# VectorE's cosine product of the second head earlier in its order, and ScalarE converts the output weights

### What is the reference?

```python
def dequant(x, qw, scales):
    return x @ ((qw.astype(jnp.float32) - 8.0) * jnp.repeat(scales, 128, axis=0))
q = dequant(h, qw_q, scales_q)     # 32 heads of 128
k = dequant(h, qw_k, scales_k)     # 8 heads
v = dequant(h, qw_v, scales_v)
q = q * cos + rotate_half(q) * sin # k likewise
attn = softmax(where(causal, q @ k.T / sqrt(128), min))
x = x + dequant(attn @ v, qw_o, scales_o)
```

### Which lines change?

VectorE now makes the cosine product of head 1, between its additions of units 7 and 8, and GpSimd makes those of heads 0, 2 and 3. The weight conversions of steps 4, 8, ... 28 go to ScalarE, at four places of its order: after the exponential, after the last copy of the queries, after the second rescale of the values, and at the end of the step. Those of step 0 stay on VectorE. A column of constants holds the -8.

```diff
@@ gpsimd, sine_q
-                elif h >= POOL_COSINES:
-                    pool.wait_ge(q_cos_dve, REP + (REP - POOL_COSINES) * (n - 1) + h - POOL_COSINES + 1)
+                elif h == DVE_HEAD:
+                    pool.wait_ge(q_cos_dve, REP + n)
                 else:
-                    pool.wait_ge(q_cos, POOL_COSINES * (n - 1) + h + 1)
+                    pool.wait_ge(q_cos, (REP - 1) * (n - 1) + h + (h < DVE_HEAD))
@@ gpsimd, body
-                    if h < POOL_COSINES:
+                    if h != DVE_HEAD:
                         cosine_q(n + 1, h)
                     sine_q(n + 1, h)
@@ scalar
+            def take_wo(n, h):
+                act.wait_ge(wo_in, 16 * (n // BLOCKS + 1))
+                act.wait_ge(out_done, PARTS * (n - 1) + KT * (h + 1))
+                sl = slice(h * HID, (h + 1) * HID)
+                nc.scalar.activation(wo[:, sl], wo_land[:, sl].bitcast(I32), ACT.Identity,
+                                     bias=con[:, ZERO:ZERO + 1]).then_inc(wo_ready, 1)
@@ scalar, body
+                new_wo = n and n % BLOCKS == 0
...
                 exps(n)
+                if new_wo:
+                    take_wo(n, 0)
...
                 take_q(n + 1, 3)
+                if new_wo:
+                    take_wo(n, 1)
                 for kt in range(KT - 1):
                     if k:
                         rescale_k(n + 2, kt)
                     rescale_v(n + 1, kt)
+                    if new_wo and kt == 1:
+                        take_wo(n, 2)
...
                 context_hi(n)
+                if new_wo:
+                    take_wo(n, 3)
@@ vector, body
                         add_out(p, p // BLOCKS, p % BLOCKS, u // KT, (u % KT,))
-                        if u % KT == KT - 1 and n % BLOCKS == 0:
-                            take_wo(n // BLOCKS, u // KT)
...
                 turn_probs(n)
-                add(6, 7, 8)
+                add(6, 7)
                 if n + 1 < STEPS:
-                    add(9)
-                    for h in range(POOL_COSINES, REP):
-                        cosine_q(n + 1, h)
-                    add(10, 11, 12, 13, 14, 15)
+                    cosine_q(n + 1, DVE_HEAD)
+                add(8)
+                if n + 1 < STEPS:
+                    add(9, 10, 11, 12, 13, 14, 15)
                     context_lo(n)
```

More of the change, by code:

```diff
@@ L50 @@
 PARTS = REP * KT
-POOL_COSINES = 3
-COS, SIN, LIM, IDN, BDG, BD32, ID32, NSIN, CON_N = 0, 32, 64, 96, 224, 228, 232, 264, 296
+DVE_HEAD = 1
+COS, SIN, LIM, IDN, BDG, BD32, ID32, NSIN, ZERO, CON_N = 0, 32, 64, 96, 224, 228, 232, 264, 296, 297
 def build(nc, a, out):
@@ L1306, in constants @@
     con[:, NSIN:NSIN + SEQ] = -con[:, SIN:SIN + SEQ]
+    con[:, ZERO] = -ZERO_POINT
     big = np.finfo(np.float32)
```

### What did one profiled run look like?

One profiled execution on the slowest core, in us unless ns is written; L12 is line 12 of the kernel. 1 busy time (PEld: TensorE's weight loads), 2 busy tenths in 40 slices (PEclk: granted clock), 3 DMA queues, 4 the chain that ended last, 5 costly groups with the idle time before them and its releaser, 6 DMA issues.

```text
span 958.9 us, 18209 instructions
## 1 busy us (share of the span) xinstructions
PE 903.1 (94%) x6779; PEld 680.2 (71%) x6779; DVE 692.4 (72%) x1016; ACT 654.2 (68%) x1088; POOL 584.8 (61%) x476
## 2 busy tenths in 40 slices
PE   6998799999999999999999999999999998789997
PEld 2335477777777777777777777777777776557776
DVE  1643378898879888987888888888878988653332
ACT  2338677877887787778877777777788786344441
POOL 0304777787687777777777777777777666411221
PEclk9998999999999999999999999999999999999999
DMA  8861121212121213112121212021211104002222
GB/s 318 345 256 33 23 67 24 78 34 67 23 77 34 68 33 89 37 53 68 44 67 24 78 34 67 23 78 34 68 33 24 23 23 135 37 23 66 87 87 66
DMA packets 34115, 68.29 MB, mean 71 GB/s; under 512 B 4929, under 2 KB 14153, under 8 KB 30578
## 3 DMA queue, kind: packets, MB, share of 16 engines
q1 hardware_dynamic: 34034, 67.22, 22.8%
HBM read 46.23 MB, written 4.19 MB: 53 GB/s over the span
## 4 chain that ended last, share of the span: by engine, by line
PE 80%; issue 8%; DVE 6%; POOL 3%; ACT 2%; DMA 1%; SPq 0%; DVEq 0%; ACTq 0%; POOLq 0%
PE bank L1056 16%; PE bank L1057 15%; PE bank L1099 11%; PE bank L1100 10%; PE bank L985 6%; PE bank L1029 5%; DVE acc L882 4%; PE bank L991 4%; PE bank L1110 4%; PE bank L1123 3%; PE bank L1125 3%; PE bank L1236 1%; POOL work L374 1%; DVE work L835 1%; PE bank L1193 1%
## 5 line engine op out<-in xcount | busy, mean ns | idle before, releaser
L882 DVE SCALAR_TENSOR_TENSOR acc<-bank,wo_scale,acc 128x512 f32<-128x512 f32 x512 | 368.7, 740 | 75.1 <-PE bank L1100 74.3
L543 ACT ACTIVATE bank<-bank,scale 128x512 f32<-128x512 f32 x384 | 237.7, 661 | 48.7 <-PE bank L1057 39.7
L1056 PE MATMUL bank<-hT_hi,w 128*128 128x512 f32 x640 | 263.2, 411 | 7.7 <-ACT bank L558 6.3
L1057 PE MATMUL bank<-hT_lo,w 128*128 128x512 f32 x640 | 253.4, 396 | 0.0
L1099 PE MATMUL bank<-ctx_hi,wo 128*128 128x512 f32 x512 | 208.5, 407 | 24.6 <-DVE acc L882 21.1
L1100 PE MATMUL bank<-ctx_lo,wo 128*128 128x512 f32 x512 | 200.6, 392 | 0.0
L374 POOL TENSOR_TENSOR work<-work,con 128x512 f32<-128x512 f32 x128 | 173.6, 1367 | 7.3
L1056 PEld LDWEIGHTS bank<-hT_hi,w 128*128 128x128 f32 x640 | 122.0, 191 | 51.0 <-ACT bank L558 16.0
L364 POOL TENSOR_TENSOR work<-work,con 128x512 f32<-128x512 f32 x93 | 120.7, 1298 | 50.9 <-ACT work L551 50.9
L1099 PEld LDWEIGHTS bank<-ctx_hi,wo 128*128 128x128 f32 x512 | 96.1, 188 | 69.8 <-DVE acc L882 39.3
L1057 PEld LDWEIGHTS bank<-hT_lo,w 128*128 128x128 f32 x640 | 122.3, 191 | 21.4
(11 more groups left out here) (114 smaller groups left out, 1246.7 us busy)
## 6 DMA issues: line engine op xcount, KB each, us to landing
acc<-in_x_taps SPq DMA_DIRECT2D x12, 1040.0 KB, 7.4
w<-in_qw SPq DMA_DIRECT2D x48, 256.0 KB, 4.2
wo_land<-in_wo SPq DMA_DIRECT2D x8, 1024.0 KB, 5.1
work<-plain_k SPq DMA_DIRECT2D x64, 128.0 KB, 2.3
work<-work SPq DMA_DIRECT2D x64, 128.0 KB, 2.3
work<-in_x_taps SPq DMA_DIRECT2D x4, 1040.0 KB, 5.6
work<-in_x SPq DMA_DIRECT2D x8, 512.0 KB, 3.6
out_x<-acc SPq DMA_DIRECT2D x16, 256.0 KB, 2.7
```

The costliest lines, as they stand in the source:

```text
L543: nc.scalar.activation(q_bank[h][:, :], q_bank[h][:, :], ACT.Copy, scale=scale_of(n // BLOCKS, C_Q + h, kt)).then_inc(q_scaled, 1)
L882: nc.vector.scalar_tensor_tensor(out=at, in0=(s_bank, v_bank)[k % 2][:, :], scalar=wo_scale[:, bass.ds(g * PARTS + KT * h + k, 1)], in1=at ...
L1056: nc.tensor.matmul(dst[:, :], at, hi, start=kt == 0, stop=False, skip_group_check=kt > 0)
L1057: return nc.tensor.matmul(dst[:, :], at, lo, start=False, stop=True, skip_group_check=kt > 0)
```

### What were the times without the change?

| | |
|---|---|
| profiled execution | 960.71 us, span 958.9 us, granted clock 0.987 |
| busy share | PE 94%, DVE 72%, ACT 68%, POOL 61% |
| chain that ended last | PE 80%, issue 8%, DVE 6%, POOL 3%, ACT 2% |
| L882 DVE, add of one unit | 512 times, 740 ns each |
| L835 DVE, cosine product | 1.38 us in the step below |
| L889 DVE, weight conversion | 32 times, median 1156 ns |
| L374 POOL, sine product | 128 times, 1367 ns each |
| L589 ACT, exponential, 128x512 in SBUF | 0.63 us in the step below |
| L558 ACT, key rescale | 96 times, 669 ns each |

### Did it help?

New time over old: 0.9755, so faster.

The changed kernel takes 938.66 us (median of 5 runs, 936.13 to 938.98), against 961.22 us for the kernel before beside it: a ratio of 0.9755, 95% interval 0.9741 to 0.9769, 22.6 us saved. The forecast was 947.5 us with a range from 942 to 955 us: the direction holds, but the gain is 1.6 times the 14 us forecast.

A forecast was written before the change was run, and what follows sets the result against it. The prediction took TensorE to bound the attention steps, waiting on VectorE's addition at unit 12. It summed 9 us (order) + 7 us (conversions) - 2 us (ScalarE's piece) = 14 us, giving 947.5 us, between 942 and 955 us.

The forecast's parts named there:

- VectorE's new order: Earlier product on VectorE: old stall of about 0.7 us replaced by a smaller one, roughly 0.3 us in each of 30 steps.
- Where the kernel was bound: Attention steps: TensorE bounds them, 94% busy, losing time once per ordinary step at unit 12, about 0.7 us.
- the new stall at unit 10: TensorE at unit 10, start moved from 341.45 to near 341.85: stall of 0.4 us and restart of 0.1 us.
- That GpSimd would take nothing back: Before the scores: GpSimd keeps seven products a step, the last ending 0.7 us earlier, so the gain should stay.
- Steps with conversions: 23.81 us against 22.82 for ordinary ones; with conversions away from VectorE, 1.0 us should go in seven steps, 7 us.
- ScalarE's second piece: Conversion after the query copies, right before a key rescale TensorE waits for: costs perhaps 0.3 us in seven steps, 2 us.
- a net 5: Conversions over seven steps: 7 us saved by leaving VectorE, less 2 us for ScalarE's piece before the key rescale.
- The other side: ScalarE delays rescales 2.6 us in seven steps, unit 10's stall equals the old: loss of 11 us, 972.5 us; slower 0.04.

### Why was the prediction wrong in its size?

**The main cause: TensorE no longer waits for VectorE's additions in the ordinary steps, and that wait went away as a whole.** The forecast gave VectorE's new order 0.3 us a step. In the 14 ordinary steps (without conversions and not behind one with them) it was 0.66 us, and 0.84 us in the 7 steps that follow one with conversions: some 15 of the 22.6 us saved. With the new order alone, the conversions left on VectorE, an ordinary step fell from 22.79 to 22.13 us, exactly as in the full change.

**Where the kernel was bound: right.** TensorE sets the pace. A step has 16 output products, units 0 to 15, and VectorE adds each to the sum; a unit waits for the addition of the unit two before it. In the kernel before TensorE waited once in an ordinary step, at unit 12, for the addition of unit 10, which stood behind VectorE's cosine product. That cost 0.61 us of delay and 0.11 us of slower restart (the next matmul followed after 0.34 instead of 0.23 us), together 0.72 us, and all of it went. From the scores to the next context matmuls an ordinary step became 0.78 us shorter; the 0.06 us beyond the 0.72 us lie spread over many matmuls, each closer to the one before by 0.02 us or less, and no run here shows why.

**The step that failed: the new stall at unit 10.** The forecast had VectorE's earlier product run 1.38 us, as before, and so hold up unit 10 by 0.4 us plus 0.1 us of restart. In the changed kernel there is no stall at all: the product takes 0.97 us, and unit 10 follows the matmul ahead after 0.22 us. The length of 1.38 us was not the product's own: it did not end before the GpSimd product that was under way when it started. In the kernel before it was this one, in the same timeline as VectorE's product at 341.87:

```profile
341.41 1.30 POOL L364 TENSOR_TENSOR work<-work,con 128x512 f32<-128x512 f32 x1
```

Before the change GpSimd still had 0.84 us to go when VectorE's product started (341.87 to 342.71), after it 0.42 us (355.02 to 355.44), and both times VectorE's product ended 0.54 to 0.55 us behind GpSimd's. One unit later in the order the same product took 1.49 us; with GpSimd idle, 0.69 us. The forecast took a time from a row without looking at what ran beside it.

**How much that is worth.** In the changed kernel with a further VectorE instruction behind the product, which moved the additions by 0.31 us, unit 10 lost 0.30 us, an ordinary step took 22.30 us and the kernel 941.0 us. The move to the earlier place thus brings 0.49 us a step even with most of the old length, and the shorter product 0.17 us. Term by term the forecast had 0.72 us less 0.5 us, which is 0.22 us and was called roughly 0.3; measured were 0.78 us, less nothing for unit 10, less 0.13 us for GpSimd.

**That GpSimd would take nothing back was a small miss.** The forecast saw 0.7 us of slack before the scores and left it at that. But GpSimd's seven products start at a ScalarE copy that stands ahead of the stall, so their end stays while the scores move up by 0.78 us, which is more than that slack: GpSimd's seven products take as long as before (338.79 to 348.24, and 354.15 to 363.61). The scores then wait for GpSimd's last sine product and start 1.23 to 1.24 us after the context matmuls, not 1.10: 0.13 us given back in the mean. 0.78 less 0.13 is 0.65 us, the step's measured 0.66 but for rounding. Without GpSimd's two products of one head the 1.10 us came back and the step fell to 22.04 us. In the ordinary steps of the changed kernel GpSimd is what binds next, for 0.1 us.

**Steps with conversions: the sum was right by luck, its terms were not.** Forecast were 0.3 us for the order, 1.0 us for taking the conversions off VectorE and 0.3 us back for ScalarE's second piece: 1.0 us; measured 0.99 us. With the conversions on ScalarE and VectorE's old order these steps already took 22.76 us, 1.03 us less than before, and with the new order beside it 22.80 us. So the order's 0.3 us was nothing here, and the net of the other two was 1.03 instead of 0.7 us. ScalarE's second piece costs about twice its forecast: ahead of a key rescale it keeps TensorE waiting (0.79 us between two matmuls instead of 0.23), and the step is 0.67 us longer than an ordinary one, 0.62 us of it there. But behind that wait unit 12 has none even in the old order: it starts 0.24 us after the matmul ahead of it. The other three pieces show no wait of their own.

**The sum by what was measured.** Beside ScalarE's conversions the new order saves 0.66 us in 14 steps, 0.82 us in 7 (22.85 to 22.03 us) and nothing in 7: some 15 us where the forecast had 9. The conversions save 7 us where it had a net 5; by the whole kernel, with the old order, 954.6 us, 6.2 us saved.

**The two halves are not independent, which the forecast's sum took them to be.** Apart they save 11.1 and 6.2 us, together 22.6 us. The new order with VectorE still converting makes the steps with conversions longer, 24.26 instead of 23.79 us: the second conversion then stands ahead of the product, and unit 10 starts 1.54 us after the matmul ahead of it. Moving the conversions away removes that too: 3 us in seven steps.

**The other side,** a loss from ScalarE's pieces at full length and an undiminished stall, did not come: only one of the four pieces cost TensorE time, about 0.6 us, and the stall was gone.

### What carries over to other kernels?

A VectorE duration read from a timeline belongs to its place: look at what GpSimd was doing in that stretch, split the time into what passes until GpSimd's instruction ends and what comes after it, and price the new place anew. When a stall on the bounding engine is taken away, count the slack of every other engine in the shortened step, not in the old one; the gain ends where the next one's slack does. And when two moves touch the same engine's queue, price them together in the steps where they meet. So too when a step gets a new wait just ahead of an old one: the old one may vanish behind it, and taking it away is then worth nothing.

### What did the runs show of the hardware?

A VectorE product of two SBUF operands (128x512, one of them a broadcast) took 0.69 us with GpSimd idle, 0.97, 1.38, 1.49 and 1.77 us beside GpSimd's products, and in the four cases it ended 0.54 to 0.56 us behind the end of the GpSimd product or products it met. The Trainium skill's page "SBUF — State Buffer", section "Who interferes with whom", says that a VectorE instruction with two SBUF inputs contends with a GpSimd instruction that reads SBUF, that the ports they share are an exclusive lock, and that issue order decides who blocks. The traces agree: in the four cases beside GpSimd VectorE's product started while a GpSimd product was under way and ended after it. The 0.97 us are 0.42 us until the GpSimd product ended and 0.55 us after it. As the product takes 0.69 us with GpSimd idle, some 0.14 us of it pass beside GpSimd's product, which is an estimate from 0.69 less 0.55.

The loss goes both ways: the GpSimd product that came next took 1.60 us in the kernel before, 1.63 us in the changed one and 1.73 us in the order one unit later, where 1.29 us is usual. A VectorE conversion from integers (SBUF to SBUF) that met a GpSimd product ended 0.29 us behind it (386.10 against 385.81, in the kernel before) and took 1.12 us, where the shortest of the 32 took 0.414 us; ScalarE's took 0.71 to 0.75 us beside GpSimd's products, and 0.72 us in the one case with GpSimd idle. VectorE's reduction of constants ran beside GpSimd's sine product in 0.39 us, near the estimate from a longer one, so it shows no such wait. TensorE's restart after a wait showed as a pitch of 0.34 us where it had waited for some tenths of a microsecond (unit 12 before, the keys' matmul in the steps with conversions), and of 0.28 to 0.30 us at the keys' second slice of ordinary steps, instead of 0.23 us.
